# Second layer in another order: value weighing, rounding passes and projections moved

## The chip, the cores and the metric

One core of one Trainium2 chip runs the kernel. The metric is the device time of one execution in microseconds; of several runs the median counts.

## The reference, cut to what matters

Two layers work on 8 x 512 tokens of 128 numbers. The change touches the second: linear attention with sigmoid features, and beside it an FFN whose inputs and weights are rounded to FP4 in blocks of 16.

```python
xn = _layernorm(x)
# attention, 16 heads of 8
q = sigmoid(xn @ Wq.T + bq); k = sigmoid(xn @ Wk.T + bk); v = xn @ Wv.T + bv
sink_incoming   = 1 / einsum(q + EPS, k.sum(2) + EPS)
source_outgoing = 1 / einsum(k + EPS, q.sum(2) + EPS)
conserved_sink   = einsum(q + EPS, (k * source_outgoing).sum(2) + EPS)
conserved_source = clip(einsum(k + EPS, (q * sink_incoming).sum(2) + EPS), -1, 1)
sink_allocation = sigmoid(conserved_sink)
source_competition = softmax(conserved_source, -1) * s
kv  = einsum('nhld,nhlm->nhdm', k, v * source_competition)
out = (q * sink_incoming) @ kv * sink_allocation
attn = out @ Wo.T + bo
# FFN; fp4(x): per block of 16, scale = max|x| / 6, round x / scale to the grid, times scale
gate = fp4(xn) @ fp4(w_gate).T; y = fp4(xn) @ fp4(w_up).T
ffn  = fp4(silu(gate) * y) @ fp4(w_down).T
x = x + attn + ffn
```

## The kernel before

The first layer ends at about 655 us of the trace. Then `second_layer_phase` works batch by batch (8 batches of 512 tokens, four tiles of 128). Each engine has its own program, written out by hand as a loop over `body(n, m)` or `body(n, m, l)`: n is the batch whose attention and gate products are made, m = n - 1 the batch whose FFN hidden values are turned and multiplied down, and l = n + 1 the batch whose tokens are normalised and rounded by VectorE. Engines meet by semaphores only, and each engine takes its instructions strictly in the order written.

TensorE (`body(n, m)`, from L1358): turns of the normalised tokens into bank 1, the query and key projections (L1369, banks 2 and 3), the value projection with its bias (L1381, L1384, bank 4), the turn of the rounded tokens `XQ` (L1303, via bank 1), `gate_product` (L1326) and `up_product` (L1330) per tile t, turns of keys and queries, `head_sums(FIRST)` and `head_sums(SECOND)` (L1311), `feature_sums` (L1320), the kv product (L1423, L1425), and for batch m per tile `turn_hidden` (L1339) and `output` (L1350, L1354). `turn_hidden(m, 0)` waits for the first half of rounded hidden units (`hq_done`), `turn_hidden(m, 2)` for the second.

ScalarE copies what was turned out of PSUM (L1460 XT, L1469 XQT, L1475 KT, L1478 QT, L1445 and L1446 hidden tiles), makes the sigmoids of query and key (L1465, L1467), silu of the gates (L1441), exp of the clipped source (L1489), the sigmoid of the allocation (L1491), and absolute values for the rounding (`abs_hidden` L1451, `abs_tokens` L1455).

VectorE: the rounding to FP4 has three parts: `fp4_scales` (L168 to L171), `fp4_units` (L196) and, once ScalarE has made the absolute values, three passes in `fp4_from_abs` (L204, L205, L206). They are done for the tokens of batch l (128x512) and for the hidden values in two halves (128x704): half 0 of batch n within body n, half 1 one body later (m). The rest: `hidden(t)` (L1578), sums and first weights (L1596 to L1598), reciprocal (L1604), moments and normalising (L1557, L1562, L1570), second weights (L1610), clip (L1619) and its neighbour copy (L1620), the value product by exp (L1627), the allocation (L1637, L1638), the kv scaling (L1641 to L1647) and the output add (L1657).

GpSimd per batch: `add_eps` (L1264, L1266) after the sigmoids, root of the variance (L1254, L1256), the addition of a bias to X (L1258), four indirect gathers of first-layer results (L1237) and two additions of them (L1245, L1248). SP stores a batch once its output add is done.

Of the kernel before, what the change touches and what calls it, by code (L numbers as in the profile page):

```python
# [17 lines left out]
TPB = S // P  # L18
# [1114 lines left out]
def second_layer_phase(nc, ctx, A, g, out):  # L1133
# [16 lines left out]
    XB = D // BLK  # L1150
# [66 lines left out]
    with nc.Block() as block:  # L1217
# [82 lines left out]
        def _(pe):  # L1300
# [58 lines left out]
            def body(n, m):  # L1359
# [3 lines left out]
                if m is not None:  # L1363
                    turn_hidden(m, 0)
                if n is not None:
                    pe.wait_ge(xt_copied, n + 1)
                    wait(pe, qs_copied, n)
                    for k in range(2):
                        nc.tensor.matmul(PS[:, 2 + k, :], WT[:, 4 + k, :], XT[:, 0, :], start=True, stop=True).then_inc(projected, 1)  # L1369
                if m is not None:  # L1370
                    output(m, 0)
                if n is not None:
                    pe.wait_ge(xq_done, n + 1)
                    turn4(1, lambda t: XQ[:, t * XB:(t + 1) * XB, :].rearrange("p b f -> p (b f)")).then_inc(xq_turned, 1)
                if m is not None:
                    turn_hidden(m, 1)
                if n is not None:
                    wait(pe, g_copied, n)
                    if m is None:
                        pe.wait_ge(bias_split, 5)  # L1380
                    nc.tensor.matmul(PS[:, 4, :], ones3[:, :], bias3[:, :, :].rearrange("p t d -> p (t d)"),  # L1381
                                     start=True, stop=False)
                    for t in range(TPB):
# [3 lines left out]
                    pe.wait_ge(xq_copied, n + 1)  # L1387
                    gate_product(n, 0)
                    up_product(n, 0)
                    pe.wait_ge(qk_sigmoid, 2 * n + 2)  # L1390
                    turn4(1, lambda t: KF[:, t * P:(t + 1) * P]).then_inc(k_turned, 1)
                if m is not None:
                    output(m, 1)
                if n is not None:
# [3 lines left out]
                    pe.wait_ge(tok_copied, 2 * n + 1)  # L1398
# [38 lines left out]
        def _(act):  # L1437
# [19 lines left out]
            def body(n, m, l):  # L1457
# [3 lines left out]
                if m is not None:  # L1461
                    copy_hidden(m, 0)
                if n is not None:
# [3 lines left out]
                    nc.scalar.activation(KF, PS[:, 3, :], ACT.Sigmoid, bias=bcol[:, 3:4], accum_out=sums[:, 1:2]).then_inc(qk_sigmoid, 1)  # L1467
                    act.wait_ge(xq_turned, n + 1)
# [4 lines left out]
                if n is not None:  # L1473
                    act.wait_ge(k_turned, n + 1)
                    nc.scalar.copy(KT[:, :], PS[:, 1, :]).then_inc(tok_copied, 1)  # L1475
# [10 lines left out]
                if n is not None:  # L1486
# [5 lines left out]
                    abs_hidden(n, 0)  # L1492
                if l is not None:
                    abs_tokens(l)
                if n is not None:
# [6 lines left out]
            body(None, None, 0)  # L1502
            body(0, None, 1)
            for n in range(1, N - 1):
                body(n, n - 1, n + 1)
# [206 lines left out]
```

## Time and profile before

| | |
|---|---|
| median of 3 runs | 930.02 us (921.29 to 935.6) |
| profiled execution | 918.97 us, span 917.2 us |
| TensorE matmul busy | 757.1 us, 83% |
| VectorE busy | 663.0 us, 72% |
| ScalarE busy | 491.1 us, 54% |
| GpSimd busy | 171.6 us, 19% |
| granted TensorE clock, mean | 0.892 |

The shares are means over quite different stages: the first 655 us belong to the first layer. In the page's slices the second layer is the last 11 or so of 40. Times in the rows are microseconds from the span's start. A granted clock of 1.00 is 2.4 GHz and 0.50 is 1.2 GHz.

### The profile page before, as it was taken

How to read it: one execution, taken by the hardware profiler on the slowest of the kernel's cores; microseconds unless marked ns; L12 is line 12 of the kernel's file. 1: busy time of each engine (PE TensorE's matmuls, PEld its weight loads, DVE VectorE, ACT ScalarE, POOL GpSimd, SP SyncE). 2: the span in 40 equal slices, each digit the busy share in tenths (PEclk: the TensorE clock that was granted, in tenths of full speed). 3: DMA queues.
4: the chain of work that ended last, by engine and by line, in shares of the span. 5: the costliest groups of instructions: out<-in, count | busy, mean ns of one | idle time of the engine just before them, and what ended most of it. 6: DMA issues, size and time to landing. Idle time of an engine off the chain costs nothing. (4 is left out here: it accounts for less than half of the span.)

```text
span 917.2 us, 15382 instructions
## 1 busy us (share of the span) xinstructions
PE 757.1 (83%) x5426; PEld 406.6 (44%) x5426; DVE 663.0 (72%) x1459; ACT 491.1 (54%) x970; POOL 171.6 (19%) x187
## 2 busy tenths in 40 slices
PE   2767299989898998989898979999177879877995
PEld 1645112322323232323223247777156667656774
DVE  6266699979898897979798214444359888888875
ACT  1334018858687776868687733333045455445552
POOL 5046375000000000000000000000444442344100
PEclk9779659989999898989899979999678899889997
DMA  6742312010101010000100001111000000000000
GB/s 154 200 147 93 97 52 87 6 45 3 49 3 49 2 49 3 27 23 4 48 1 3 1 24 55 50 55 42 20 13 12 24 13 18 18 24 11 13 13 23
DMA packets 51327, 36.03 MB, mean 39 GB/s; under 512 B 6798, under 2 KB 49142, under 8 KB 51254
## 3 DMA queue, kind: packets, MB, share of 16 engines
q1 hardware_dynamic: 48080, 30.07, 11.4%
q0 software_dynamic: 2304, 4.46, 1.8%
q8 instruction: 44, 0.72, 0.3%
q10 hardware_dynamic: 870, 0.54, 0.2%
q14 instruction: 29, 0.24, 0.1%
HBM read 18.80 MB, written 13.63 MB: 35 GB/s over the span
## 5 line engine op out<-in xcount | busy, mean ns | idle before, releaser
L1068 DVE TENSOR_REDUCE c_MX<-PS 128x1 f32<-128x512 f32 x512 | 321.5, 679 | 46.7 <-PE PS L917 45.2
L1050 ACT ACTIVATE PR<-PS 128x512 f32<-128x512 f32 x512 | 283.0, 600 | 130.7 <-PE PS L935 127.3
L917 PE MATMUL PS<-K,ARENA 48*128 48x512 bf16 x512 | 194.1, 416 | 16.0 <-PEq L598 7.2
L935 PE MATMUL PS<-ARENA,K 64*128 64x512 bf16 x512 | 185.1, 403 | 0.0
L948 PE MATMUL PS<-PR,VB 128*32 128x256 f32 x2048 | 171.1, 407 | 1.0 <-ACT c_OS L1040 0.5
L1237 POOL DMA_INDIRECT WALL<-results_sorted,d_slots x32 | 37.0, 1157 | 503.7 <-DVE d_slots L1522 495.3
L917 PEld LDWEIGHTS PS<-K,ARENA 48*128 48x128 bf16 x512 | 45.2, 95 | 168.7 <-DVE c_MX L1068 123.3
L827 DVE TENSOR_TENSOR b_HX<-PS,b_SG 128x352 f32<-128x352 f32 x40 | 21.0, 524 | 63.2 <-ACT b_SG L797 63.2
L948 PEld LDWEIGHTS PS<-PR,VB 128*32 128x32 f32 x2048 | 41.6, 110 | 50.7 <-issue 33.7
L749 PE MATMUL PS<-WALL,b_XBT 128*128 x160 | 57.1, 481 | 0.0
L935 PEld LDWEIGHTS PS<-ARENA,K 64*128 64x128 bf16 x512 | 44.6, 94 | 13.1 <-ACT PR L1050 5.8
L968 PE MATMUL PS<-ident,c_OS 128*128 128x128 f32 x128 | 44.9, 354 | 1.2 <-ACT c_OS L1040 0.7
L797 ACT ACTIVATE b_SG<-PS 128x352 f32<-128x352 f32 x40 | 18.6, 464 | 37.9 <-PE PS L749 37.9
L1445 ACT COPY WALL<-PS 128x256 f32<-128x256 f32 x32 | 11.9, 372 | 44.9 <-PE PS L1339 44.9
L1339 PE MATMUL PS<-ident,ARENA 128*128 128x128 f32 (+1 forms) x96 | 18.8, 310 | 19.6 <-DVE ARENA L206 19.6
L880 POOL DMA_INDIRECT tokens_sorted<-XNORM,SLOT x32 | 31.3, 978 | 19.2 <-issue 19.2
L968 PEld LDWEIGHTS PS<-ident,c_OS 128*128 128x128 f32 x128 | 18.7, 147 | 34.9 <-issue 33.7
L767 PE MATMUL PS<-WALL,b_HT 128*128 (+1 forms) x240 | 33.4, 275 | 0.5 <-ACT b_YB L802 0.5
L749 PEld LDWEIGHTS PS<-WALL,b_XBT 128*128 128x128 f32 x160 | 28.3, 197 | 10.6 <-issue 1.5
L1354 PE MATMUL PS<-WF,WALL 128*128 128x128 f32 (+1 forms) x192 | 30.6, 301 | 0.6 <-ACT WALL L1446 0.6
L767 PEld LDWEIGHTS PS<-WALL,b_HT 128*128 128x128 f32 (+1 forms) x240 | 29.9, 191 | 0.7 <-issue 0.7
L1354 PEld LDWEIGHTS PS<-WF,WALL 128*128 128x128 f32 (+1 forms) x192 | 27.5, 216 | 1.5 <-ACT WALL L1446 1.5
(251 smaller groups left out, 1217.1 us busy)
## 6 DMA issues: line engine op xcount, KB each, us to landing
qk_parts<-TURNS SPq DMA_DIRECT2D x8, 512.0 KB, 2.9
ARENA<-qk_parts SPq DMA_DIRECT2D x96, 32.0 KB
K<-qk_parts SPq DMA_DIRECT2D x48, 64.0 KB
tokens_sorted<-zeros SPq DMA_DIRECT2D x1, 2560.0 KB, 10.9
b_XB<-tokens_sorted SPq DMA_DIRECT2D x40, 64.0 KB, 1.9
results_sorted<-b_YB SPq DMA_DIRECT2D x40, 64.0 KB, 1.5
VB<-V SPq DMA_DIRECT2D x8, 288.0 KB
X<-in_L_attn_x SPq DMA_DIRECT2D x8, 256.0 KB, 6.3
```

The source lines that it names most:

```text
L749: mm = nc.tensor.matmul(PS[:, bank + par, 0:I], XBT[:, par, :], WALL[:, ds(e, 1), k:k + I].rearrange("p a i -> p (a i)"), start=True, stop ...
L767: mm = nc.tensor.matmul(PS[:, YBK, 0:D], HT[0:w, lane % 2, c * P:(c + 1) * P], WALL[0:w, ds(e, 1), k:k + P].rearrange("p a h -> p (a h)"), ...
L827: nc.vector.tensor_tensor(HX[:, lane % 2, :], PS[:, UB + lane % 2, 0:I], SG[:, lane % 2, :], ALU.mult).then_inc(h_made, 1)
L880: pool.indirect_dma_start(out=XS[:, :], out_offset=bass.IndirectOffsetOnAxis(ap=SLOT[:, t:t + 1], axis=0), in_=XNORM[:, t, :], in_offset=None,
L917: nc.tensor.matmul(PS[:, k % TURNS, :], Q2[strip, par, r, j % PAIR, t * P:(t + 1) * P], K2[strip, par, r, :], start=True, stop=True).then_ ...
L935: nc.tensor.matmul(PS[:, SCB + k % TURNS, :], K2[strip, par, r, t * P:(t + 1) * P], Q2[strip, par, r, HEAD[i] % PAIR, :], start=True, stop ...
L948: mm = nc.tensor.matmul(PS[32 * j:32 * j + 32, OB, q], VB[:, par, k:k + 32], PR[:, u % 2, j, q], start=(t == 0 and half == 0), stop=(t == ...
L968: tr = nc.tensor.transpose(PS[:, MB, t * P:(t + 1) * P], OS[:, t * P:(t + 1) * P], ident[:, :])
L1050: nc.scalar.activation(PR[:, u % 2, HEAD[j], :], PS[:, SCB + k % TURNS, :], ACT.Exp).then_inc(exp_done, 1)
L1068: nc.vector.tensor_reduce(MX[:, r % 2, j, t:t + 1], PS[:, k % TURNS, :], AX.X, ALU.max, negate=True).then_inc(mx_read, 1)
L1237: pool.indirect_dma_start(out=YG[:, t, :], out_offset=None, in_=YS[:, :], in_offset=bass.IndirectOffsetOnAxis(ap=slots[:, t:t + 1], axis=0 ...
L1354: mm = nc.tensor.matmul(y, HT[0:w, t % 2, c * P:(c + 1) * P], WF[0:w, (2 * IC + c) * P:(2 * IC + c + 1) * P], start=False, stop=(c == IC - 1))
```

## The change

The order of instructions on three engines. No instruction is added or taken out.

- VectorE: the value product by exp stands right behind the clip and its copy, ahead of `hidden(2)`. `hidden(3)` and the output add stand right behind the kv scaling. Behind them come the unit pass of the first hidden half, then the scales and units of the next tokens, then the three long passes of the first hidden half, then the three of the tokens.
- TensorE: bias, query, key and value projections run ahead of `turn_hidden(m, 0)`, the key turn ahead of `output(m, 0)`, and `head_sums(FIRST)` and `output(m, 1)` ahead of the first gate and up product. The turn of `XQ` also waits for the copy of the keys, as both use bank 1.
- ScalarE: `abs_hidden(n, 0)` moves from the end of body n to behind the token copy of body n + 1, `abs_tokens` from the end of a body to behind the two sigmoids of the next, the key copy ahead of the copy of `XQ`. There is no leading body for the tokens alone.

```diff
@@ -1360,42 +1360,42 @@
                 if n is not None:
                     pe.wait_ge(normed, n + 1)
                     turn4(1, lambda t: XN[:, 0, t, :]).then_inc(xt_turned, 1)
-                if m is not None:
-                    turn_hidden(m, 0)
-                if n is not None:
-                    pe.wait_ge(xt_copied, n + 1)
-                    wait(pe, qs_copied, n)
-                    for k in range(2):
-                        nc.tensor.matmul(PS[:, 2 + k, :], WT[:, 4 + k, :], XT[:, 0, :], start=True, stop=True).then_inc(projected, 1)
-                if m is not None:
-                    output(m, 0)
-                if n is not None:
-                    pe.wait_ge(xq_done, n + 1)
-                    turn4(1, lambda t: XQ[:, t * XB:(t + 1) * XB, :].rearrange("p b f -> p (b f)")).then_inc(xq_turned, 1)
-                if m is not None:
-                    turn_hidden(m, 1)
-                if n is not None:
                     wait(pe, g_copied, n)
                     if m is None:
                         pe.wait_ge(bias_split, 5)
                     nc.tensor.matmul(PS[:, 4, :], ones3[:, :], bias3[:, :, :].rearrange("p t d -> p (t d)"),
                                      start=True, stop=False)
+                    pe.wait_ge(xt_copied, n + 1)
+                    wait(pe, qs_copied, n)
+                    for k in range(2):
+                        nc.tensor.matmul(PS[:, 2 + k, :], WT[:, 4 + k, :], XT[:, 0, :], start=True, stop=True).then_inc(projected, 1)
                     for t in range(TPB):
                         mm = nc.tensor.matmul(PS[:, 4, t * P:(t + 1) * P], XT[:, 0, t * P:(t + 1) * P], WT[:, 6, :],
                                               start=False, stop=(t == TPB - 1))
                     mm.then_inc(projected, 1)
+                if m is not None:
+                    turn_hidden(m, 0)
+                if n is not None:
+                    pe.wait_ge(qk_sigmoid, 2 * n + 2)
+                    turn4(1, lambda t: KF[:, t * P:(t + 1) * P]).then_inc(k_turned, 1)
+                if m is not None:
+                    output(m, 0)
+                if n is not None:
+                    pe.wait_ge(xq_done, n + 1)
+                    pe.wait_ge(tok_copied, 2 * n + 1)
+                    turn4(1, lambda t: XQ[:, t * XB:(t + 1) * XB, :].rearrange("p b f -> p (b f)")).then_inc(xq_turned, 1)
+                if m is not None:
+                    turn_hidden(m, 1)
+                if n is not None:
+                    pe.wait_ge(first_weights, n + 1)
+                    pe.wait_ge(eps_added, 2 * n + 2)
+                    head_sums(FIRST, 0, first_sums)
+                if m is not None:
+                    output(m, 1)
+                if n is not None:
                     pe.wait_ge(xq_copied, n + 1)
                     gate_product(n, 0)
                     up_product(n, 0)
-                    pe.wait_ge(qk_sigmoid, 2 * n + 2)
-                    turn4(1, lambda t: KF[:, t * P:(t + 1) * P]).then_inc(k_turned, 1)
-                if m is not None:
-                    output(m, 1)
-                if n is not None:
-                    pe.wait_ge(first_weights, n + 1)
-                    pe.wait_ge(eps_added, 2 * n + 2)
-                    head_sums(FIRST, 0, first_sums)
-                    pe.wait_ge(tok_copied, 2 * n + 1)
                     turn4(1, lambda t: QF[:, t * P:(t + 1) * P]).then_inc(q_turned, 1)
                     gate_product(n, 1)
                 if m is not None:
@@ -1454,25 +1454,29 @@
                 act.wait_ge(t_units, l + 1)
                 nc.scalar.activation(XM[:, :, :], XQ[:, :, :], ACT.Abs, scale=2.0 ** 22).then_inc(t_abs, 1)
 
-            def body(n, m, l):
+            def body(n, m):
                 if n is not None:
                     act.wait_ge(xt_turned, n + 1)
                     nc.scalar.copy(XT[:, 0, :], PS[:, 1, :]).then_inc(xt_copied, 1)
                 if m is not None:
-                    copy_hidden(m, 0)
+                    abs_hidden(m, 0)
                 if n is not None:
                     act.wait_ge(projected, 3 * n + 1)
                     nc.scalar.activation(QF, PS[:, 2, :], ACT.Sigmoid, bias=bcol[:, 2:3], accum_out=sums[:, 0:1]).then_inc(qk_sigmoid, 1)
                     act.wait_ge(projected, 3 * n + 2)
                     nc.scalar.activation(KF, PS[:, 3, :], ACT.Sigmoid, bias=bcol[:, 3:4], accum_out=sums[:, 1:2]).then_inc(qk_sigmoid, 1)
+                    abs_tokens(n)
+                if m is not None:
+                    copy_hidden(m, 0)
+                if n is not None:
+                    act.wait_ge(k_turned, n + 1)
+                    nc.scalar.copy(KT[:, :], PS[:, 1, :]).then_inc(tok_copied, 1)
                     act.wait_ge(xq_turned, n + 1)
                     nc.scalar.copy(XQT[:, :], PS[:, 1, :]).then_inc(xq_copied, 1)
                 if m is not None:
                     copy_hidden(m, 1)
                     abs_hidden(m, 1)
                 if n is not None:
-                    act.wait_ge(k_turned, n + 1)
-                    nc.scalar.copy(KT[:, :], PS[:, 1, :]).then_inc(tok_copied, 1)
                     silu(n, 0)
                     act.wait_ge(q_turned, n + 1)
                     nc.scalar.copy(QT[:, :], PS[:, 1, :]).then_inc(tok_copied, 1)
@@ -1489,22 +1493,16 @@
                     nc.scalar.activation(EX[:, :, :], EX[:, :, :], ACT.Exp).then_inc(exp_done, 1)
                     act.wait_ge(sk_copied, n + 1)
                     nc.scalar.activation(AL[:, :, :], SK[:, :, :], ACT.Sigmoid).then_inc(alloc, 1)
-                    abs_hidden(n, 0)
-                if l is not None:
-                    abs_tokens(l)
-                if n is not None:
                     act.wait_ge(qs_turned, n + 1)
                     wait(act, y_made, n)
                     nc.scalar.copy(AO[:, :], PS[:, 2, :]).then_inc(qs_copied, 1)
                     act.wait_ge(g_made, n + 1)
                     nc.scalar.copy(GO[:, :], PS[:, 4, 0:D]).then_inc(g_copied, 1)
 
-            body(None, None, 0)
-            body(0, None, 1)
-            for n in range(1, N - 1):
-                body(n, n - 1, n + 1)
-            body(N - 1, N - 2, None)
-            body(None, N - 1, None)
+            body(0, None)
+            for n in range(1, N):
+                body(n, n - 1)
+            body(None, N - 1)
 
         @block.vector
         def _(dve):
@@ -1618,20 +1616,11 @@
                     sink, source = (PS[:, 3, SECOND].rearrange("p (a t h) -> p a t h", a=2, h=H)[:, a, :, :] for a in range(2))
                     nc.vector.tensor_scalar(EX[:, :, :], source, 1.0, -1.0, ALU.min, ALU.max).then_inc(clipped, 1)
                     nc.vector.tensor_copy(SK[:, :, :], sink).then_inc(sk_copied, 1)
-                    hidden(2)
-                if l is not None:
-                    fp4_scales(nc, token_step, xn, token_scales)
-                if n is not None:
                     dve.wait_ge(exp_done, n + 1)
                     dve.wait_ge(projected, 3 * n + 3)
                     nc.vector.tensor_tensor(by_head(VT), by_head(PS[:, 4, :].rearrange("p (t d) -> p t d", d=D)),
                                             spread(EX[:, :, :]), ALU.mult).then_inc(v_weighed, 1)
-                    if m is not None:
-                        dve.wait_ge(ht_turned, TPB * m + 2)
-                    fp4_units(nc, blocks(HX), hidden_scales, blocks(HQ), halves[0], h_units)
-                if l is not None:
-                    fp4_units(nc, xn, token_scales, XQ[:, :, :], tokens, t_units)
-                if n is not None:
+                    hidden(2)
                     dve.wait_ge(alloc, n + 1)
                     wait(dve, qs_turned, n)
                     step(nc.vector.tensor_tensor(AL[:, :, :], AL[:, :, :], IN[:, 0:TPB, :], ALU.mult))
@@ -1646,17 +1635,24 @@
                                                  RZ[:, :].unsqueeze(2).to_broadcast([P, H, HD]), ALU.mult))
                     nc.vector.scalar_tensor_tensor(KV[:, :], PS[:, 3, KVZ.start:KVZ.start + P], float(S), ZH[:, :],
                                                    ALU.mult, ALU.mult).then_inc(kv_masked, 1)
-                    quantize(0, n, early_step)
-                if l is not None:
-                    dve.wait_ge(t_abs, l + 1)
-                    fp4_from_abs(nc, token_step, token_scales, XQ[:, :, :], XM[:, :, :], tokens, xq_done)
+                    hidden(3)
                 if m is not None:
                     dve.wait_ge(y_made, m + 1)
                     dve.wait_ge(bo_added, m + 1)
                     x = X[:, ds(m * TPB, TPB), :]
                     nc.vector.tensor_tensor(x, PS[:, 0, :].rearrange("p (t d) -> p t d", d=D), x, ALU.add).then_inc(x2_done, 1)
                 if n is not None:
-                    hidden(3)
+                    if m is not None:
+                        dve.wait_ge(ht_turned, TPB * m + 2)
+                    fp4_units(nc, blocks(HX), hidden_scales, blocks(HQ), halves[0], h_units)
+                if l is not None:
+                    fp4_scales(nc, token_step, xn, token_scales)
+                    fp4_units(nc, xn, token_scales, XQ[:, :, :], tokens, t_units)
+                if n is not None:
+                    quantize(0, n, early_step)
+                if l is not None:
+                    dve.wait_ge(t_abs, l + 1)
+                    fp4_from_abs(nc, token_step, token_scales, XQ[:, :, :], XM[:, :, :], tokens, xq_done)
                 assert l is None or counts[0] == TOKEN_STEPS, counts
                 assert n is None or counts[1] == FLOW_STEPS, counts
                 assert n is None or counts[2] == HALF_STEPS, counts
```

## Rows read from the trace of the kernel before

**Rows 1.** Timeline, VectorE's L1619: start us, us, instruction, [idle before <-releaser]

```profile
687.66 0.22 DVE L1619 TENSOR_SCALAR WALL<-PS 128x64 f32<-128x64 f32 x1
...
745.04 0.22 DVE L1619 TENSOR_SCALAR WALL<-PS 128x64 f32<-128x64 f32 x1 [0.61 <-PE PS L1311]
...
775.14 0.22 DVE L1619 TENSOR_SCALAR WALL<-PS 128x64 f32<-128x64 f32 x1 [0.62 <-PE PS L1311]
...
892.79 0.23 DVE L1619 TENSOR_SCALAR WALL<-PS 128x64 f32<-128x64 f32 x1 [1.77 <-PE PS L1311]
```

**Rows 2.** Timeline of VectorE, from the clip at 745.04 to L1598; first a pass at 700

```profile
700.28 0.98 DVE L206 SCALAR_TENSOR_TENSOR WALL<-WALL 128x512 f32<-128x512 f32 x1
...
745.65 0.52 DVE L1578 TENSOR_TENSOR ARENA<-PS,ARENA 128x352 f32<-128x352 f32 x1 [0.26 <-PE PS L1330]
...
747.75 0.69 DVE L1627 TENSOR_TENSOR WALL<-PS,WALL 128x512 f32<-128x512 f32 x1
...
749.76 0.22 DVE L1637 TENSOR_TENSOR WALL<-WALL 128x64 f32<-128x64 f32 x1
...
751.49 0.29 DVE L1647 SCALAR_TENSOR_TENSOR WALL<-PS,WALL 128x128 f32<-128x128 f32 x1
...
753.53 1.83 DVE L206 SCALAR_TENSOR_TENSOR ARENA<-ARENA,WALL 128x704 f32<-128x704 f32 x1
755.29 1.75 DVE L204 SCALAR_TENSOR_TENSOR WALL<-WALL 128x512 f32<-128x512 f32 x1
...
757.81 0.69 DVE L206 SCALAR_TENSOR_TENSOR WALL<-WALL 128x512 f32<-128x512 f32 x1
...
759.57 0.89 DVE L168 TENSOR_REDUCE WALL<-ARENA 128x44 f32<-128x704 f32 x1
...
762.56 0.23 DVE L1598 TENSOR_SCALAR WALL<-WALL,d_sums 128x16 f32<-128x16 f32 x1
```

**Rows 3.** Timeline of GpSimd

```profile
699.78 0.94 POOL L1264 TENSOR_SCALAR a_QF<-a_QF 128x512 f32<-128x512 f32 x1
...
753.32 1.30 POOL L1245 TENSOR_TENSOR WALL<-WALL,brow 128x512 f32<-128x512 f32 x1 [1.73 <-DMA WALL<-results_sorted,d_slots]
```

**Rows 4.** Timeline of ScalarE

```profile
746.86 0.26 ACT L1491 ACTIVATE WALL<-WALL 128x64 f32<-128x64 f32 x1
```

**Rows 5.** Timeline of TensorE

```profile
676.98 1.04 PE L1311 MATMUL PS<-WALL,a_QF 128*128 128x16 f32 x8 [1.91 <-POOL a_KF L1266]
...
755.42 0.90 PE L1339 MATMUL PS<-ident,ARENA 128*128 128x128 f32 x3 [2.67 <-DVE ARENA L206]
...
762.78 0.76 PE L1326 MATMUL PS<-WF,WALL 128*128 128x352 f32 x2
...
763.96 0.60 PE L1303 MATMUL PS<-ident,a_KF 128*128 128x128 f32 x4
764.40 0.39 PE L1350 MATMUL PS<-WALL 128*128 128x128 f32 x2
...
765.29 0.96 PE L1311 MATMUL PS<-WALL,a_QF 128*128 128x16 f32 x8
```

**Rows 6.** Busy time by stretch: stretch, length, PE, PEld, DVE, ACT, POOL, PEclk, DMA share, GB/s

```profile
760.00:780.00 20.00, 18.01 (x134) 16.20 (x134) 15.63 (x43) 11.23 (x22) 6.43 (x7) 0.99 0.08 20
...
760.00:761.00 1.00, 1.00 (x8) 1.00 (x8) 0.93 (x3) 0.56 (x2) 0.29 (x1) 0.74 0.72 203
```

**Rows 7.** Timelines of VectorE, TensorE and ScalarE behind the last clip

```profile
899.83 0.68 DVE L1657 TENSOR_TENSOR X<-PS,X 128x512 f32<-128x512 f32 x1
...
900.98 0.89 DVE L168 TENSOR_REDUCE WALL<-ARENA 128x44 f32<-128x704 f32 x1
...
906.57 0.89 DVE L206 SCALAR_TENSOR_TENSOR ARENA<-ARENA,WALL 128x704 f32<-128x704 f32 x1
...
899.97 0.55 PE L1339 MATMUL PS<-ident,ARENA 128*128 128x128 f32 x3 [2.16 <-DVE ARENA L206]
...
903.88 0.80 ACT L1451 ACTIVATE ARENA<-ARENA 128x704 f32<-128x704 f32 x1
```

More of the change, by code:

```diff
@@ L1386, in body @@
                     mm.then_inc(projected, 1)
-                    pe.wait_ge(xq_copied, n + 1)
-                    gate_product(n, 0)
-                    up_product(n, 0)
+                if m is not None:
+                    turn_hidden(m, 0)
+                if n is not None:
                     pe.wait_ge(qk_sigmoid, 2 * n + 2)
@@ L1397, in body @@
                     head_sums(FIRST, 0, first_sums)
-                    pe.wait_ge(tok_copied, 2 * n + 1)
+                if m is not None:
+                    output(m, 1)
+                if n is not None:
+                    pe.wait_ge(xq_copied, n + 1)
+                    gate_product(n, 0)
+                    up_product(n, 0)
                     turn4(1, lambda t: QF[:, t * P:(t + 1) * P]).then_inc(q_turned, 1)
```

## The prediction

> **What bounds the kernel now.** I read the page first (span, the slices, the chain's lines), then 20 us stretches of the second layer, then the timelines of VectorE, TensorE, ScalarE and GpSimd over one batch, last the clock in 1 us stretches. Everything before 655 us is untouched, so only the eight batches of the second layer can move. I mark a batch by its clip, L1619. The first clip is at 687.66, the eighth and last at 892.79 [rows 1], so seven periods take 205.13 us, 29.3 each. One shown period runs from 745.04 to 775.14, 30.10.
>
> In that period VectorE is the limit in the first part and TensorE in the second. From the clip VectorE works on with hardly a wait to the end of L1598 at 762.56 + 0.23 = 762.79 [rows 2], 17.75 after the clip. TensorE idles 2.67 us for the first half of rounded FFN units (the last pass of `quantize(0)`, L206, 753.53 + 1.83) [rows 2, 5] and then has no gap until the next clip. From 760 to 780 VectorE is busy 15.63 of 20 us [rows 6]: it is the one that waits there. Two things lengthen the period. GpSimd's additions hold up VectorE's passes that read two SBUF operands: the L206 pass takes 1.83 where it takes 0.89 alone [rows 2, 7], and the L204 after it 1.75 where a pass of its size takes 0.69, so 0.94 + 1.06 = 2.0. And after the gap TensorE's granted clock is at its lower level, 1.2 of 2.4 GHz, until 760.5 (0.74 over 760 to 761) [rows 6], 5.1 us after the burst began at 755.42.
>
> **The change, part by part.** No instruction is added or removed, and no DMA moves in its queue: SP's store and GpSimd's gathers stay where they are. What changes is who stands behind whom. I walk the new order from the clip, t = 0.
>
> *VectorE.* Between the clip and L1598 the new order has exactly the instructions of the old one. The wait of 0.26 ahead of `hidden(2)` [rows 2] is covered by the value product. In its place comes a wait for ScalarE: the step that weighs the allocation, L1637, needs the sigmoid at 746.86 + 0.26 [rows 4], t = 2.08, since exp and sigmoid are in two tables and nothing of that is moved. Ahead of it stand only the clip and its copy, the value product (0.69) and `hidden(2)` (0.52), about 1.3 with their overlap, so the waits are 0.77 (exp's included). The token scales and the two unit passes that used to cover this come later. From L1637 to the KV product L1647 is 1.73 [rows 2], so KV starts at 3.83, against 6.45 before. The attention chain is 2.6 us earlier, and TensorE turns the next tokens that much earlier.
>
> *GpSimd.* It starts the addition L1245 at 753.32, t = 8.28 [rows 3], set by `normed` and the gathers, which don't move. In the new order `quantize(0)` starts about t = 8.2, so the same 2.0 are lost, in its passes. New is `add_eps`: before, it waited for the sigmoids, which now are done long before GpSimd has finished its additions at about 11.5, so its two instructions come at once, beside the passes of `fp4_from_abs`. Price by the nearest row: an L206 pass of 0.69 took 0.98 beside L1264 (0.94 there, its own wait included) [rows 2, 3]. That is 0.29 each, 0.58 per batch. Bounds: 0, and the whole 0.62 twice if it always comes first. I take 0.58.
>
> Sum: L1598 ends at 17.75 - 0.26 + 0.77 + 0.58 = 18.84. The first half of units is rounded before the token passes (3 of 0.7, with 0.58 of GpSimd beside them) and the stretch from L168 to L1598 (762.79 - 759.57 = 3.2): at about 12.9, where it was 10.3. Each later thing on TensorE that needs it is 2.6 late: `turn_hidden(m, 0)`, and behind it in the queue the key turn and `output(m, 0)`.
>
> *TensorE.* Projections, value product and bias now run ahead of `turn_hidden(m, 0)`, at t about 5.6 to 8.3 in place of 11 and more. Their time is off the path. TensorE then idles from 8.3 to 12.9. Behind `turn_hidden(m, 1)` the queue stands at `head_sums(FIRST)`, for `first_weights` at 18.84 + 0.05. Before, gate and up product 0 and `output(m, 1)` lay ahead of it. Now they are behind it. From its first matmul (765.29) to the clip (775.14) is 9.85. Added are two products of 352 columns, 763.96 - 762.78 = 1.18, and `output(m, 1)`, 765.29 - 764.40 = 0.89 [rows 5]: 11.92. `hidden(0)`, the reciprocal and the rest of VectorE's work hang behind these, with `quantize(1)` (2.75) done in the meantime, so this chain is TensorE's alone.
>
> So the period is 18.84 + 0.05 + 11.92 = 30.8. The last of the seven has no gather beside it (L206 0.89, as in [rows 7]): 2.6 less, 28.2. Seven take 6 x 30.8 + 28.2 = 213.1, which is 8.0 more than 205.1.
>
> *First batch.* Its heads start at 676.98, held by GpSimd's key step [rows 5]. The two products now come behind (1.2, or 2.4 at the lower clock), and the ScalarE pass of token 0 stands behind two sigmoids, so its rounding is later. Bounds 1.2 and 3.8. I take 3.0.
>
> *Tail.* KV starts 3.83 after the last clip. Then `hidden(3)` and the output add (1.15) [rows 7], the unit pass (0.89), and ScalarE's 0.8: `quantize(0)` runs from 6.95 to 9.7. ScalarE's second pass stays behind the copies of two turned tiles; it started 903.88 - 899.97 = 3.91 after the first turn. So 9.75 + 3.91 + 0.83 + 2.75 = 17.2 for the second half, where it was 906.57 + 0.89 - 892.79 = 14.7 [rows 1, 7]. That costs 2.5 (1.3 if the clock is at its upper level, where VectorE's unit pass ends last).
>
> *Clock.* The gap before 12.9 is longer than the 2.67 that lowered the clock before [rows 5, 6]. At the lower level the five pieces up to `turn_hidden(m, 1)` (three turns of 3 or 4 tiles and a half more, four tiles being 764.40 - 763.96 = 0.44, and an output of 0.89, in all 2.4) take twice that and end at about 18.1, 5.2 after the burst began, against a return after 5.1. It is a near thing. If it returns, nothing is on the path; if not, half of the next 5.1 is, 2.55 per batch. I take 2.0 in all, bounds 0 and 18.
>
> The Trainium skill ("SBUF — State Buffer", Who interferes with whom) says that the shared port pair is an exclusive lock held for a whole instruction. The L206 pass of 1.83 agrees. By that rule alone `add_eps` could cost its full 2 x 0.62, and the sum would be 4 us higher.
>
> **How the numbers follow.** 8.0 + 3.0 + 2.5 + 2.0 = 15.5 on the profiled execution, 918.97 (span 917.2), so about 934.5. The median of the runs, 930.02, lies 11 above that execution. The scatter of the runs hits both kernels, so I add the difference to the median: 945.5, and I say 945, 1.6% more.
>
> **Rivals.**
> 1. *The lower clock reaches the critical chain.* TensorE's short gap before `head_sums(FIRST)` keeps the clock down and the chain of 11.92 starts with 5.1 us at half speed. For it: three gaps per batch where there was one long one. Against it: the granted clock came back 5.1 us after the burst in [rows 6]. 7 x 2.55 = 18 in place of 2: 961. It decides from a half-clock remainder of about 1 us. Chance 0.23. The skill's page "TensorE: Matmul & The Clock Gate" (Why this matters for your kernels) asks for no long idle gaps between bursts, and speaks for this rival.
> 2. *The GpSimd lock moves off the passes.* If the additions came 3 us earlier they would lie beside the token scales, which read one SBUF operand: 2.6 less in six periods, 945 - 15 = 930. Against it: the gathers set 753.32 and aren't touched. Chance 0.12.
> 3. *The chain behind the first weights is not the limit*, since VectorE has fewer waits than I think. VectorE alone needs 30.1 less some 3.5 of waits (4.4 idle in 20 us [rows 6]), plus 0.77 and 0.58: 27.9, last 25.3, seven 192.9. That is 12 less and with first batch and tail 7 less: 923. Against it: `hidden(0)` can't run before `up_product(n, 0)`, 3.9 us after the first weights. Chance 0.10.
>
> My forecast has 0.50, and 0.05 is left for what I don't see. A measurement of this kernel can tell about 2% from no change, which is 911 and 949. My forecast's own range is 938 to 952, so about a quarter of its chance is beyond 949. Slower 0.36, within 2% 0.58, faster 0.06. The range takes in rivals 1 to 3: 922 to 962.
>
> **What would show it.** Right: the value product 0.6 after the clip, a wait at L1637 for ScalarE, KV near 3.8, TensorE idle from 8 to 13 for the L206 pass, again idle ahead of `head_sums(FIRST)`, whose start is about 18.9 after the clip, and a period near 30.8; L204 to L206 lengthened for tokens too. Wrong: a period under 29.3, `head_sums(FIRST)` starting before t = 18 or released by something other than L1598; no lengthened passes; a lower granted clock after t = 19 (rival 1).

## The result, and the profile after

| | before | after |
|---|---|---|
| median of the runs | 927.27 us (4 runs, 921.29 to 935.6) | 957.11 us (4 runs, 954.7 to 959.83) |
| span of the profiled execution | 917.2 us | 952.9 us |
| mean granted TensorE clock | 0.892 | 0.874 |

The ratio is 1.0345, with a 95% interval of 1.0268 to 1.0422: the changed kernel is slower by about 3.5%. The range of 922 to 962 holds it. The forecast of 945 is 12 us too low: its term for the clock was far too small, and what came is rival 1, the lower clock on TensorE's critical chain.

The profiled span is 35.7 us longer. The clips (now L1617) say where. These rows of VectorE's timeline answer to [rows 1]:

```profile
691.73 0.23 DVE L1617 TENSOR_SCALAR WALL<-PS 128x64 f32<-128x64 f32 x1
...
727.17 0.23 DVE L1617 TENSOR_SCALAR WALL<-PS 128x64 f32<-128x64 f32 x1 [0.62 <-PE PS L1311]
...
761.23 0.23 DVE L1617 TENSOR_SCALAR WALL<-PS 128x64 f32<-128x64 f32 x1 [0.61 <-PE PS L1311]
...
793.62 0.23 DVE L1617 TENSOR_SCALAR WALL<-PS 128x64 f32<-128x64 f32 x1 [0.61 <-PE PS L1311]
...
926.14 0.23 DVE L1617 TENSOR_SCALAR WALL<-PS 128x64 f32<-128x64 f32 x1 [1.77 <-PE PS L1311]
```

Seven periods take 926.14 - 691.73 = 234.4 us, 29.3 more than the 205.1 before. Four more lie ahead of the first clip and 2.4 behind the last. The seven are 35.4, 34.1, 32.4, 33.9, 34.1, 34.1 and 30.4. No work was added, so full periods that differ by 3 us point at the clock, or at where a wait falls.

Within one period, the third, from 761.23 (the shortest of the six full ones), VectorE did almost exactly what the walk said. Its rows, answering to [rows 2]:

```profile
761.78 0.69 DVE L1621 TENSOR_TENSOR WALL<-PS,WALL 128x512 f32<-128x512 f32 x1 [0.19 <-ACT WALL L1493]
...
763.35 0.22 DVE L1626 TENSOR_TENSOR WALL<-WALL 128x64 f32<-128x64 f32 x1 [0.45 <-ACT WALL L1495]
...
765.16 0.29 DVE L1636 SCALAR_TENSOR_TENSOR WALL<-PS,WALL 128x128 f32<-128x128 f32 x1
...
769.33 0.89 DVE L204 SCALAR_TENSOR_TENSOR ARENA<-ARENA 128x704 f32<-128x704 f32 x1
770.25 1.84 DVE L205 SCALAR_TENSOR_TENSOR ARENA<-ARENA 128x704 f32<-128x704 f32 x1
772.12 1.83 DVE L206 SCALAR_TENSOR_TENSOR ARENA<-ARENA,WALL 128x704 f32<-128x704 f32 x1
773.88 1.09 DVE L204 SCALAR_TENSOR_TENSOR WALL<-WALL 128x512 f32<-128x512 f32 x1
775.01 0.98 DVE L205 SCALAR_TENSOR_TENSOR WALL<-WALL 128x512 f32<-128x512 f32 x1
...
779.61 0.23 DVE L1596 TENSOR_SCALAR WALL<-WALL,d_sums 128x16 f32<-128x16 f32 x1
...
785.71 0.53 DVE L1576 TENSOR_TENSOR ARENA<-PS,ARENA 128x352 f32<-128x352 f32 x1 [2.76 <-PE PS L1330]
```

The value product starts 0.55 behind the clip, the allocation step waits for ScalarE and starts at 2.12, the KV product at 3.93 (it was 6.45), and the first weights are ready at 18.61 (forecast 18.84). GpSimd's additions lengthen L205 and L206 by 0.95 and 0.94, and `add_eps` the two passes behind them by 0.40 and 0.29. The last row is the news: VectorE then stands idle for 2.76 us until TensorE's up product 0.

TensorE in the same period (answers to [rows 5]):

```profile
768.92 1.05 PE L1373 MATMUL PS<-WT,TURNS 128*128 128x128 f32 x8
774.01 0.55 PE L1339 MATMUL PS<-ident,ARENA 128*128 128x128 f32 x3 [4.03 <-DVE ARENA L206]
...
777.68 0.67 PE L1339 MATMUL PS<-ident,ARENA 128*128 128x128 f32 x3
779.89 1.06 PE L1311 MATMUL PS<-WALL,a_QF 128*128 128x16 f32 x8 [1.54 <-DVE WALL L1596]
...
782.50 1.49 PE L1354 MATMUL PS<-WF,WALL 128*128 128x128 f32 x6
783.78 1.30 PE L1326 MATMUL PS<-WF,WALL 128*128 128x352 f32 x2
```

It idles 4.03 us ahead of `turn_hidden(m, 0)` and 1.54 ahead of `head_sums(FIRST)`. From 779.89 to the next clip at 793.62 are 13.7 us, where the forecast had 11.92. The same six down-products of `output` took 0.83 before and take 1.49 here. The busy time by stretch (columns as in [rows 6]; PEclk is the third number from the right) says why:

```profile
773.00:774.00 1.00, 0.00 (x0) 0.00 (x0) 1.00 (x2) 0.00 (x0) 0.91 (x2) 1.00 0.00 0
774.00:775.00 1.00, 0.99 (x7) 0.99 (x8) 0.97 (x1) 0.40 (x2) 0.92 (x2) 0.81 0.00 0
775.00:776.00 1.00, 1.00 (x7) 1.00 (x6) 0.98 (x1) 0.72 (x2) 0.45 (x1) 0.50 0.00 0
778.00:779.00 1.00, 0.35 (x3) 0.09 (x1) 0.93 (x3) 0.95 (x3) 0.00 (x0) 0.98 0.00 0
780.00:781.00 1.00, 1.00 (x10) 1.00 (x10) 0.80 (x1) 0.98 (x2) 0.00 (x0) 1.00 0.00 0
781.00:782.00 1.00, 1.00 (x9) 1.00 (x8) 0.97 (x2) 0.47 (x1) 0.00 (x0) 0.73 0.00 0
782.00:783.00 1.00, 1.00 (x6) 1.00 (x6) 0.91 (x2) 0.00 (x0) 0.00 (x0) 0.50 0.00 0
784.00:785.00 1.00, 1.00 (x3) 0.54 (x3) 0.00 (x0) 0.00 (x0) 0.00 (x0) 0.57 0.00 0
...
710.00:720.00 10.00, 9.49 (x34) 7.95 (x35) 4.71 (x10) 3.12 (x4) 0.00 (x0) 0.50 0.00 0
```

The clock falls to its lower level (0.50 of 2.4 GHz) twice in this period: about 0.6 us after the first burst has begun, and again about 1.6 us after the chain has begun, although it was at its full 1.00 in the gap itself. In the first period, the one of 35.4 us, it was at 0.50 for the whole of 710 to 720, the first 9.5 of the 16.7 us from `head_sums(FIRST)` to the clip.

The fourth, fifth and sixth periods go another way. There the clock falls once, still in the long gap, and doesn't return between the two bursts. Of the fourth, TensorE's timeline and the busy time by stretch:

```profile
806.39 0.90 PE L1339 MATMUL PS<-ident,ARENA 128*128 128x128 f32 x3 [4.04 <-DVE ARENA L206]
...
812.27 1.89 PE L1311 MATMUL PS<-WALL,a_QF 128*128 128x16 f32 x8 [0.92 <-DVE WALL L1596]
```

```profile
805.00:806.00 1.00, 0.00 (x0) 0.00 (x0) 1.00 (x1) 0.00 (x0) 0.91 (x2) 0.67 0.00 0
806.00:819.00 13.00, 11.69 (x49) 10.76 (x50) 8.65 (x15) 4.24 (x9) 1.75 (x2) 0.50 0.00 0
```

The low stretch lasts over 13 us, and 6.7 of them lie on the chain, which takes 15.3 us (812.27 to the clip at 827.56).

### The profile page after: what moved, and what is told of

It reads as the page before. It is cut to its first block and busy times, and to the rows that moved or that the text cites. A ratio compares the mean times of both kernels' runs of the same rounds, so it can differ in the third digit from the quotient of the medians.

```text
span 952.9 us, 15390 instructions
## 1 busy us (share of the span) xinstructions
PE 779.5 (82%) x5426; PEld 426.5 (45%) x5426; DVE 666.2 (70%) x1459; ACT 491.5 (52%) x970; POOL 176.7 (19%) x187
## 5 line engine op out<-in xcount | busy, mean ns | idle before, releaser
L1237 POOL DMA_INDIRECT WALL<-results_sorted,d_slots x32 | 33.9, 1060 | 504.0 <-DVE d_slots L1520 495.6
L1576 DVE TENSOR_TENSOR ARENA<-PS,ARENA 128x352 f32<-128x352 f32 x32 | 16.6, 518 | 36.4 <-PE PS L1330 36.4
L1441 ACT ACTIVATE ARENA<-PS 128x352 f32<-128x352 f32 x32 | 14.9, 464 | 46.6 <-PE PS L1326 46.1
L1354 PE MATMUL PS<-WF,WALL 128*128 128x128 f32 (+1 forms) x192 | 38.0, 353 | 0.8 <-ACT WALL L1446 0.8
L797 ACT ACTIVATE b_SG<-PS 128x352 f32<-128x352 f32 x40 | 18.6, 464 | 38.1 <-PE PS L749 38.1
L1354 PEld LDWEIGHTS PS<-WF,WALL 128*128 128x128 f32 (+1 forms) x192 | 34.4, 263 | 2.1 <-ACT WALL L1446 2.1
```

Of the source, the lines that this page charges most:

```text
L1237: pool.indirect_dma_start(out=YG[:, t, :], out_offset=None, in_=YS[:, :], in_offset=bass.IndirectOffsetOnAxis(ap=slots[:, t:t + 1], axis=0 ...
L1354: mm = nc.tensor.matmul(y, HT[0:w, t % 2, c * P:(c + 1) * P], WF[0:w, (2 * IC + c) * P:(2 * IC + c + 1) * P], start=False, stop=(c == IC - 1))
```

## The experiments

All ratios are to the kernel before, measured on the same chip; "periods" is the sum of the seven clip-to-clip times in the run's own trace (205.1 before, 234.4 after). The mark "t" is again the time behind a clip.

| run | ratio | 95% interval | periods |
|---|---|---|---|
| fill_both_gaps | 1.0108 | 1.0013 to 1.0203 | 213.4 |
| fill_long_gap | 1.0347 | 1.0294 to 1.0401 | 233.4 |
| fill_short_gap | 1.0162 | 1.0078 to 1.0246 | 215.8 |
| gates_first | 1.0032 | 0.9988 to 1.0077 | 206.8 |
| all_ahead_unfilled | 1.0066 | 1.0022 to 1.0109 | 206.1 |
| all_ahead_filled | 0.9982 | 0.9947 to 1.0017 | 201.9 |
| vector_order_only | 1.0200 | 1.0102 to 1.0299 | 224.7 |
| other_engines_only | 1.0375 | 1.0253 to 1.0497 | 244.6 |
| narrow_additions | 1.0210 | 1.0161 to 1.0259 | 220.7 |
| before_filled | 1.0037 | 1.0006 to 1.0068 | 208.9 |
| before_gathers_early | 0.9969 | 0.9932 to 1.0006 | 197.6 |
| reworked_order | 0.9929 | 0.9890 to 0.9968 | 196.1 |

Theory 1: the loss beyond the forecast is the lower clock in the chain from `head_sums(FIRST)` to the clip. Rival: the order itself costs it and the clock only shows that TensorE is less busy.

**Both gaps filled.** TensorE turns the identity into columns of PSUM that nobody reads, so nothing else changes.

```diff
+            def fill(bank, count):
+                for _ in range(count):
+                    nc.tensor.transpose(PS[:, bank, 3 * P:4 * P], ident[:, :], ident[:, :])
                 if m is not None:
+                    if n is not None:
+                        fill(7, 32)
                     turn_hidden(m, 0)
...
                 if n is not None:
+                    if m is not None:
+                        fill(3, 18)
                     pe.wait_ge(first_weights, n + 1)
```

> The changed kernel, with idle turns of the identity on TensorE in its two gaps per batch: 32 ahead of turn_hidden(m, 0), 18 ahead of the wait for first_weights (about 3.5 and 2.0 us at the upper clock). They write a part of PSUM that nobody reads. Theory 1 (the lower clock in the chain from head_sums(FIRST) to the clip): the granted clock stays at 1.00, that chain takes 11.9 us in every batch, the period falls from 34 to about 30.8, the ratio to the kernel before from 1.035 to 1.01 to 1.015. Theory 2 (the order itself costs it all, the clock only shows it): the clock is up but the ratio stays above 1.03.

Measured 1.0108, with the interval's lower end at 1.0013. TensorE's `head_sums(FIRST)` (L1315 there) and, in the second fence, the busy time by stretch from the first burst to the end of the chain:

```profile
777.57 1.06 PE L1315 MATMUL PS<-WALL,a_QF 128*128 128x16 f32 x8 [0.17 <-DVE WALL L1604]
```

```profile
771.00:789.00 18.00, 16.67 (x127) 14.72 (x125) 14.80 (x35) 8.15 (x18) 4.87 (x6) 1.00 0.00 1
```

The clock stays at 1.00, the chain takes 12.1 (the clip comes at 789.64), and the seven periods take 213.4, where the forecast's sum without any clock loss was 213.1. So the walk of the order was right, and the other 21 us are the clock's, which stays at 1.00 from the second period to the last clip once both gaps are filled. The Trainium skill ("TensorE: Matmul & The Clock Gate", Why this matters for your kernels) asks for no long idle gaps between bursts; the trace agrees for the two gaps together. Taken one by one, though, the longer gap was the cheap one here, as the next two runs show.

**Which gap?** The same turns in one gap at a time, the other left empty.

> The changed kernel with the 32 idle turns in the long gap only; the gap ahead of head_sums(FIRST), about 2.2 us, stays empty. If the long gap alone lowers the clock, this is as good as filling both (period 30.8, ratio 1.011). If the short gap lowers it too, the chain behind it starts at the lower clock in some batches: period 31 to 33, ratio 1.015 to 1.03.

> The changed kernel with the 18 idle turns ahead of the wait for first_weights only; the long gap of 4 us stays empty. Filling only the long gap left the period at 34.05, filling both gave 30.7. If the short gap right ahead of the chain is what puts the chain at the lower clock, the burst that starts behind the long gap now runs on into the chain and the clock is back after some 5 us, near the chain's start: period 30.8 to 32, ratio 1.01 to 1.02. If both gaps must be filled, it stays at 1.035.

Filling the long gap alone gives nothing (1.0347, above the range expected for it); filling the short one alone gives most of it (1.0162). Two fences, TensorE's timeline and the busy time by stretch, are of the run with the long gap filled, the third, by stretch again, of the one with the short gap filled:

```profile
781.76 1.55 PE L1315 MATMUL PS<-WALL,a_QF 128*128 128x16 f32 x8 [2.13 <-DVE WALL L1602]
```

```profile
779.00:781.00 2.00, 0.62 (x6) 0.37 (x4) 1.86 (x5) 1.02 (x3) 0.00 (x0) 1.00 0.03 8
782.00:783.00 1.00, 1.00 (x8) 1.00 (x7) 0.90 (x2) 0.98 (x2) 0.00 (x0) 0.58 0.00 0
783.00:789.00 6.00, 6.00 (x22) 4.94 (x22) 1.78 (x2) 0.80 (x2) 0.00 (x0) 0.50 0.00 0
```

```profile
770.00:773.00 3.00, 0.00 (x0) 0.00 (x0) 2.96 (x2) 0.00 (x0) 2.83 (x3) 1.00 0.00 0
774.00:777.00 3.00, 3.00 (x16) 2.93 (x15) 2.90 (x5) 1.01 (x3) 0.74 (x1) 0.50 0.00 0
777.00:778.00 1.00, 1.00 (x10) 1.00 (x9) 0.90 (x4) 0.79 (x3) 0.00 (x0) 0.87 0.00 0
779.00:791.00 12.00, 12.00 (x91) 10.63 (x90) 8.70 (x25) 6.04 (x12) 1.33 (x3) 1.00 0.01 1
```

With the long gap filled the clock never falls there, the pieces end earlier, the short gap grows to 2.13, and right behind it the chain itself runs at 0.50 for over 6 us. With the short gap filled the clock falls behind the long gap, on work that isn't late, and is back before the chain. What a gap costs depends on what stands right behind it. The short gap ahead of the critical chain was the dear one, not the 4 us gap. This also fits the fourth to sixth periods of the changed kernel, where the clock is already down from the long gap: with the short gap filled the same burst runs on, and the clock is back within about 4 us (0.87 over 777 to 778), not 12.6.

**Real work in the short gap.** The cheapest mend moves two products back.

```diff
                 if n is not None:
+                    pe.wait_ge(xq_copied, n + 1)
+                    gate_product(n, 0)
+                    up_product(n, 0)
                     pe.wait_ge(first_weights, n + 1)
                     pe.wait_ge(eps_added, 2 * n + 2)
                     head_sums(FIRST, 0, first_sums)
                 if m is not None:
                     output(m, 1)
                 if n is not None:
-                    pe.wait_ge(xq_copied, n + 1)
-                    gate_product(n, 0)
-                    up_product(n, 0)
```

> The changed kernel, with gate_product(n, 0) and up_product(n, 0) back ahead of the wait for first_weights. Theory 1: the two products fill most of the gap ahead of head_sums(FIRST) and leave the chain behind it (1.2 us at the upper clock, 2.4 at the lower), so the period falls by 1.5 to 2.5 us from 34 and the ratio to about 1.02. If instead VectorE's own work were what sets the period, nothing changes (1.035).

1.0032, better than the 1.02 expected: the two products shorten the chain by 1.2 us per batch, and the clock is up on it, so the seven periods are 6.6 shorter than with both gaps filled. Moving `output(m, 1)` ahead of the wait as well, without and with the 32 turns in the long gap:

> The changed kernel with gate product 0, up product 0 and output(m, 1) all ahead of the wait for first_weights, with no idle turns. With the 32 turns in the long gap the period was 29.06. The real work closes the short gap, so the clock should be back before the chain: period 29.0 to 29.6, ratio 0.998 to 1.005. If the long gap matters by itself, period above 30.

> The changed kernel with gate product 0, up product 0 and output(m, 1) all ahead of the wait for first_weights, and 32 idle turns of the identity in TensorE's long gap ahead of turn_hidden(m, 0). Theory 1: no lower clock on the chain and a chain of 9.85 behind the first weights at about 18.7: period 28.6 to 29.0 (VectorE's own work from the first weights to the clip is about 9.5), seven periods about 200, so 5 below the kernel before; first batch and tail keep their 5 to 6 more. Ratio 0.995 to 1.005. Rival (VectorE is the limit once TensorE is relieved, the locks with it): period stays at 29.5, ratio 1.003 as with the two products alone.

The two are at 1.0066, a little above its range, and 0.9982. Without the turns the six full periods are 29.2 to 30.6, with them 29.1 to 29.4. With them the seven sum to 3.2 less than before, and first batch and tail, 2.0 and 2.4 us longer than before, take that back.

**The halves alone.** VectorE's new order with the old TensorE and ScalarE, and the reverse (whole engine programs exchanged, no other edit).

> The kernel before with only VectorE's new order; TensorE and ScalarE in the old one. Half of the first rounded hidden units comes 2.6 us later and the old TensorE queue has 20 us of work behind it, so theory 1 expects the worst of both: period about 32.5 to 34, ratio 1.02 to 1.035. If the loss sits in TensorE's order alone, this one is at 1.00.

> The kernel before with only the new orders of TensorE and ScalarE; VectorE in the old one. ScalarE now makes the absolute values of the first hidden half only behind the token copy, so VectorE waits for them about 3 us right behind the kv scaling (its old order has nothing in between). Theory 1 expects a period of 33 or more and a ratio of 1.03 to 1.05; if VectorE's new order were the whole loss, 1.00.

1.020 and 1.0375: each half is slower than before by itself. One row of each, TensorE ahead of `turn_hidden(m, 0)` in the first, VectorE ahead of `fp4_from_abs` in the second:

```profile
767.41 0.90 PE L1339 MATMUL PS<-ident,ARENA 128*128 128x128 f32 x3 [7.59 <-DVE ARENA L206]
```

```profile
768.51 1.94 DVE L204 SCALAR_TENSOR_TENSOR ARENA<-ARENA 128x704 f32<-128x704 f32 x1 [2.92 <-ACT ARENA L1451]
```

Without the projections moved ahead, TensorE has nothing to do for 7.59 us. In the second, ScalarE makes the absolute values at their new, later place, while VectorE's old order asks for them right behind the kv scaling, and waits 2.92 us. The orders belong together, so neither of these two halves can be kept as it is. How much of each loss is again the lower clock wasn't separated.

**The lock.** GpSimd's two additions cut to 4 columns for batches 2 to 7.

```diff
-                nc.gpsimd.tensor_tensor(YG[:, :, :], YG[:, :, :], ...
+                nc.gpsimd.tensor_tensor(YG[:, :, 0:k], YG[:, :, 0:k], ...
-                nc.gpsimd.tensor_tensor(X[:, tiles, :], X[:, tiles, :], YG[:, :, :], ...
+                nc.gpsimd.tensor_tensor(X[:, tiles, 0:k], X[:, tiles, 0:k], YG[:, :, 0:k], ...
```

> The changed kernel with the two GpSimd additions of batches 2 to 7 cut to 4 of 128 columns (most of the first layer's FFN result is left out of these batches, so their output isn't the reference's). This takes away the lock on VectorE's rounding passes. Theory (2.0 us of the lock in six periods, all ahead of the first weights): first weights 2.0 earlier, period 2.0 shorter unless the clock eats it, ratio 1.015 to 1.025 in place of 1.035. If the passes were long for another reason, they stay at 1.83 and the ratio at 1.035.

1.0210, though this kernel leaves out work and its output isn't the reference's. The periods fall by 13.7, 2.3 for each of the six with additions. Part of that is the clock: with the same mean granted clock of 0.89 a period takes 30.5 here (from 760.86) and 32.4 in the changed kernel (from 761.23), 1.9 apart, which is what the passes had lost. VectorE's passes:

```profile
770.79 0.89 DVE L206 SCALAR_TENSOR_TENSOR ARENA<-ARENA,WALL 128x704 f32<-128x704 f32 x1
771.60 1.10 DVE L204 SCALAR_TENSOR_TENSOR WALL<-WALL 128x512 f32<-128x512 f32 x1
```

L206 is back to 0.89; L204 behind it stays long, since `add_eps` still runs. GpSimd's side of the lock shows in the changed kernel, where its own instructions grow as well (alone 0.62 for L1264, 1.26 for L1245):

```profile
769.52 1.82 POOL L1245 TENSOR_TENSOR WALL<-WALL,brow 128x512 f32<-128x512 f32 x1 [2.20 <-DMA WALL<-results_sorted,d_slots]
...
773.30 1.14 POOL L1264 TENSOR_SCALAR a_QF<-a_QF 128x512 f32<-128x512 f32 x1
```

**The same cures on the kernel before.** Turns in its gaps (22 ahead of `turn_hidden(m, 0)`, 15 ahead of the kv product), and the gathers one batch earlier.

> The kernel before with 22 idle turns of the identity ahead of turn_hidden(m, 0) and 15 ahead of the kv product. Theory 1: the lower clock cost the kernel before up to 2.5 us on TensorE's part of the period, so the period falls from 29.3 to 28 to 28.8 and the ratio to 0.985 to 0.995. If the turns delay work that was on time, 1.00 or more.

1.0037: a miss. The clock was up at the projections, which then ended early, and TensorE stood ahead of `output(m, 0)`, whose bank VectorE frees with the output add (TensorE's timeline, then the busy time by stretch):

```profile
760.24 0.46 PE L1354 MATMUL PS<-WALL 128*128 128x128 f32 x2 [2.01 <-DVE X L1664]
```

```profile
760.00:761.00 1.00, 0.76 (x5) 0.79 (x6) 0.97 (x3) 0.00 (x0) 0.00 (x0) 0.80 0.00 0
761.00:764.00 3.00, 3.00 (x15) 2.84 (x15) 2.59 (x8) 1.09 (x4) 0.00 (x0) 0.50 0.34 93
```

The gap had only moved, and the clock fell behind its new place. Even the two periods without any low stretch (29.9 each, mean clock 1.00) take about what the second to sixth of the kernel before take on average (30.0). So the lower clock at the projections seems to have cost the kernel before nothing that VectorE did not hide; that the turns themselves delayed something isn't ruled out.

```diff
-    YG = lay(TPB, D)
+    YG2 = lay(2 * TPB, D)
...
                 add_eps(n)
                 tokens(n + 1)
-                if not (isinstance(n, int) and n == N - 2):
-                    gather(n + 2)
-                    add_first_layer(n + 2)
+                if n < N - 2:
+                    add_first_layer(n + 2)
+                if n < N - 3:
+                    gather(n + 3)
...
             gather(1)
             add_first_layer(1)
+            gather(2)
             body(0)
```

> The kernel before with the four gathers of a batch issued one batch earlier into a second buffer, so that the two GpSimd additions run right behind the bias addition (about t = 1 to 3.5 behind the clip), beside VectorE's products that read PSUM, in place of t = 8.3 to 11.5, beside the rounding passes. The lock theory: passes L206 and L204 back to 0.89 and 0.69, first half of rounded units about 2 us earlier, period 2 us shorter, ratio 0.985 to 0.99. If TensorE holds the period whatever VectorE does, 1.00.

0.9969, a miss: within its noise of no change, though the periods fall by 7.5 us in all, to 28.2. The passes are short again (VectorE):

```profile
760.70 0.89 DVE L206 SCALAR_TENSOR_TENSOR ARENA<-ARENA,WALL 128x704 f32<-128x704 f32 x1
761.51 0.69 DVE L204 SCALAR_TENSOR_TENSOR WALL<-WALL 128x512 f32<-128x512 f32 x1
```

But 2.0 of VectorE became 1.1 of period: in the period from 779.61 TensorE has no wait from 792.53 to the clip, so its own work limits there. And the first batch grew by 6.5 us, as the extra gather now stands in GpSimd's queue ahead of `add_eps(0)`, which starts at 681.19 for 675.51 before: from VectorE's first instruction of the layer to the first clip are 694.74 - 656.39 = 38.4, where it was 687.66 - 655.84 = 31.8.

**All together.** The order with gate, up and output ahead, 14 turns in the long gap, gathers early, and ScalarE's second absolute values of the tail ahead of a copy.

> All together: the changed kernel with gate product 0, up product 0 and output(m, 1) ahead of the wait for first_weights, 14 idle turns in the long gap (which the missing lock shortens to 2 us), the gathers one batch earlier, and in the tail ScalarE's second absolute values ahead of the copy of turned tile 1. Theory 1 with the lock theory: first weights at 16.7 behind the clip, period about 27, seven periods 189 to 192 in place of 205; first batch 3 more; ratio 0.98 to 0.99. Rival: TensorE's own work (22.5 us and its waits) or ScalarE stops it at 28.5, ratio 0.995.

0.9929, with an interval of 0.9890 to 0.9968: the one version whose interval lies wholly below the kernel before, by 0.7%. It misses the expected range, as its six full periods are about 28.2, not 27: the rival, TensorE's own work as the limit, was nearer. In the period from 777.92 TensorE has no wait from 793.95 to the clip. The additions now meet the allocation step (first fence, VectorE; alone 0.22), and in the first batch the third gather again stands ahead of `add_eps(0)`, so that TensorE waits (second fence):

```profile
751.76 1.34 DVE L1639 TENSOR_TENSOR WALL<-WALL 128x64 f32<-128x64 f32 x1 [0.45 <-ACT WALL L1508]
```

```profile
681.22 1.86 PE L1319 MATMUL PS<-WALL,a_QF 128*128 128x16 f32 x8 [6.10 <-POOL a_KF L1268]
```

Issuing that gather behind `add_eps(0)` is the next thing to try; it wasn't tried.

## Why the prediction was right and where it was wrong

- *VectorE's walk*: right. Value product, allocation wait, KV and first weights came at 0.55, 2.12, 3.93 and 18.6, against 0.6, 2.1, 3.83 and 18.84.
- *GpSimd's lock*: right in place and size, 1.9 in the passes of `quantize(0)` and 0.7 for `add_eps` (forecast 2.0 and 0.58). By the lock rule of the Trainium skill ("SBUF — State Buffer", Who interferes with whom) alone, `add_eps` could have cost up to 1.24. VectorE's passes grew by 0.69, and GpSimd's L1264 by 0.52 at the same time, so both sides waited.
- *TensorE's chain*: its length without the clock was right. With both gaps filled it took 12.1 for 11.92, and the seven periods 213.4 for 213.1. That the sum is so close is partly luck. The forecast took the 0.58 for `add_eps` off the last period too, but it runs there as well (its passes L204 and L205 take 1.30 and 1.18 for 0.89), so that period was 28.8 for 28.2, and in the period from 759.18 the first weights came 0.5 earlier than forecast.
- *First batch and tail*: right. From VectorE's first instruction of the layer to the first clip it grew by 3.4 (35.2 for 31.8; forecast 3.0), behind the last clip by 2.4 (forecast 2.5). In the tail VectorE waits 2.54 for ScalarE's absolute values, which start behind two copies, as said (VectorE's and ScalarE's timelines of the changed kernel):

```profile
940.87 0.89 DVE L204 SCALAR_TENSOR_TENSOR ARENA<-ARENA 128x704 f32<-128x704 f32 x1 [2.54 <-ACT ARENA L1451]
```

```profile
940.05 0.80 ACT L1451 ACTIVATE ARENA<-ARENA 128x704 f32<-128x704 f32 x1
```

- *Clock*: this is the step that failed. The prediction took "2.0 in all, bounds 0 and 18". It was 21: 234.4 measured less 213.4 with the gaps filled. The reasoning asked only whether the burst behind the long gap would last until the clock returned. It took the short gap ahead of `head_sums(FIRST)` as harmless when the clock was up. fill_long_gap shows the reverse: that gap alone costs 20 of the 21 us. The upper bound failed too, since the return after 5.1 us in [rows 6] was that of a burst without a gap behind it. In the changed kernel the short gap comes first, and in the fourth period the clock returned 12.6 us after the burst had begun (806.39 to 819.0). The arithmetic had a slip besides: twice 2.4 behind 12.9 is 17.7, not 18.1, so at 4.8 against a return after 5.1 the prediction's own rule pointed to the dear case.

- *Rivals*: rival 1 came, with 0.23 the likeliest of the three, at 957 for its 961. Its mechanism, a short gap that keeps the clock down, is what the fourth to sixth periods show; in the third the clock had returned and fell again. Its nearness in time is partly luck: the profiled spans differ by 35.7 us where it had 31.5, and the forecast started from a median of three runs before, 930.02, where four gave 927.27. Rival 2 (the lock moves away) and rival 3 (the chain isn't the limit) didn't; VectorE's idle 2.76 us ahead of `hidden(0)` speaks against the third. The forecast of 1.6% more had the right sign and half the size.

## What to carry to other kernels

When an order is changed, look at what stands right behind each gap that TensorE gets. A gap of about 2 us ahead of the critical chain cost 20 us over seven batches here (233.4 for 213.4), a gap of 4 us ahead of work with slack 2.4 (215.8 for 213.4), and the first was closed by real work that can run ahead of the wait (gates_first). A walk of the new order from rows of the old trace hit the sum of the periods within 0.3 us in 213 where the clock was held, and single periods within 0.6; the clock needs its own line, with a bound from the longest low stretch that any trace shows. An engine relieved of a wait moves that wait on to the next semaphore, as the filled kernel before shows.

## What was not expected of the hardware

- The granted clock in a gap doesn't tell what the work behind it will get. It was still at 1.00 in the short gap of the third period of the changed kernel and fell about 1.6 us into the chain, in fill_long_gap about 0.4 us into it. In the long gap of the fourth period it fell 1.0 us before TensorE was busy again, and in the kernel before 1.7 us before the burst at 755.42 (busy time by stretch, kernel before):

```profile
753.00:755.00 2.00, 0.00 (x0) 0.00 (x0) 1.97 (x2) 0.38 (x1) 1.60 (x2) 0.67 0.00 0
```

- Turns of the identity, 50 per batch, whose results nobody reads, made the changed kernel 2.3% faster (1.0108 for 1.0345).
- The same program had periods of 32.4, 34.1 and 35.4 us in one execution, with the same instructions; what differed was how long, and where in the period, the clock stayed at 0.50.
